# Four-layer conditional transformer: from the second layer on, attention outputs are packed and normalised where they lie, with ones beside each head's values and a partition shuffle, in place of a transpose there and a transpose back

### Which function is being tuned?

```python
def _attend(q, k, v):
    attn = jnp.einsum('bhnd,bhsd->bhns', q, k) * SCALE
    attn = jax.nn.softmax(attn, axis=-1)
    o = jnp.einsum('bhns,bhsd->bhnd', attn, v)
    B, _, N, _ = q.shape
    return o.transpose(0, 2, 1, 3).reshape(B, N, D)
...
xm = _ln(x) * (1.0 + sc_sa) + sh_sa
qkv = (xm @ qkv_w + qkv_b).reshape(B, N, 3, H, HD)
...
x = x + g_sa * (_attend(q, k, v) @ sa_proj_w + sa_proj_b)
xn = _ln(x)
q = _heads(xn @ q_w + q_b)
kv = (context @ kv_w + kv_b).reshape(B, S, 2, H, HD)
...
x = x + (_attend(q, k, v) @ ca_proj_w + ca_proj_b)
xm = _ln(x) * (1.0 + sc_ff) + sh_ff
h = jax.nn.gelu(xm @ fc1_w + fc1_b, approximate=True)
x = x + g_ff * (h @ fc2_w + fc2_b)
```

### Which lines change?

For layers 2 to 4 (`packed(l)`, 96 of the 128 units) `out_turn`, `out_back` and `ot` are gone. The buffer of values is filled with ones, and even heads' values go into columns 0 to 15 of their 32, odd heads' into columns 16 to 31, so that `V` writes, for each head, 16 rows of values and 16 rows of its sum. `o` (ScalarE) copies both halves of the bank, swapped and scaled by the parity mask; `on` (VectorE) adds the other parity from PSUM, which gives packed values and packed sums, shuffles the sums by 16 partitions, takes the reciprocal of all 128x256 of them and multiplies. In layer 4 GpSimd does the multiplication (`nm`). The value bias is added when the values are copied (`ve`). In all layers `oT` has two buffers, and the tables `ORDER`, `SPANS` and `TRANSFERS` are written anew for the steps that are there; of these tables one line of each side is shown.

```diff
-SPANS = (1, PAIRS, 2 * PAIRS, 3 * PAIRS, N - 2)
+SPANS = (1, PAIRS - 1, PAIRS, 2 * PAIRS, 3 * PAIRS - 1, 3 * PAIRS, N - 2)
...
 ORDER = {
...
-        """t.X5-1 t.X6-1 out_proj.S1+0 t.X7-1 v.S0+1 V.X1-1 S.S0+1 out_turn.X1-1 x_turn.X0+0 k.X0+0 out_back.X1-1
...
+        """k.S0+1 V.S1+0 out_proj.X0-1 down.M0-2 out_proj.S1+0 S.S0+1 t.X4-1 t.X5-1 t.X6-1 t.X7-1 v.S0+1 V.X1-1
...
 }
...
+def packed(l):
+    return l > 0
 def applies(kind, l, a, i, j):
 
     cfg = LAYER[l]
     topk = cfg["topk"] and a == X
     if kind in ("rest", "xe", "mask"):
         return topk
+    if kind in ("out_turn", "out_back", "ot"):
+        return not packed(l)
+    if kind == "nm":
+        return cfg["rope"]
+    if kind == "w_bv":
+        return j == PAIRS - 1 and l == 1
...
+UNIT_NO = {unit: n for n, unit in enumerate(UNITS)}
+ALIKE_BEFORE = {}
+for _packed in (False, True):
+    _alike = [unit for unit in UNITS if packed(unit[0] // PAIRS) == _packed]
+    ALIKE_BEFORE.update(zip(_alike[1:], _alike))
...
-        oT = sb("oT", [P, KC, T])
+        oT = sb("oT", [P, 2, KC, T])
+        bv = sb("bv", [P, 2, C])
...
+        packs = arena[:, at_rows:at_rows + 2 * C].rearrange("p (k n) -> p k n", k=2)
+        sums = arena[:, at_rows + 2 * C:at_rows + 3 * C]
...
+        def rows_free(engine, g, a, i):
+            n = UNIT_NO[g, a, i]
+            if n >= 2:
+                wait(engine, "out_proj", *UNITS[n - 2])
...
-            nc.gpsimd.memset(vaug[:, :, :, :, :].rearrange("p a s h x -> p (a s h x)"), 0.0).then_inc(s_zero, 1)
-            pool.wait_ge(s_zero, 1)
-            for a in range(2):
-                for q in range(2):
-                    nc.gpsimd.memset(vaug[:, a, q, :, D:D + 1], 1.0).then_inc(s_zero, 1)
+            nc.gpsimd.memset(vaug[:, :, :, :, :].rearrange("p a s h x -> p (a s h x)"), 1.0).then_inc(s_ones, 1)
...
+                elif kind == "nm":
+                    wait(pool, "on", g, a, i)
+                    rows_free(pool, g, a, i)
+                    nc.gpsimd.tensor_tensor(oT[:, UNIT_NO[g, a, i] % 2, :, :].rearrange("p c t -> p (c t)"), packs[:, 0, :], sums,
+                                            ALU.mult).then_inc(s["nm"], 1)
...
                 elif kind == "o":
                     wait(act, "V", g, a, i)
-                    u = UNIT_BEFORE.get((g, a, i))
+                    u = ALIKE_BEFORE.get((g, a, i))
+                    if packed(l):
+                        if u is not None:
+                            wait(act, "on", *u)
+                        for k in range(2):
+                            ins = nc.scalar.activation(odd[:, k, :], work_bank(("V", g, a, i))[:, (1 - k) * C:(2 - k) * C], ACT.Copy,
+                                                       scale=parity[:, 1:2])
+                        ins.then_inc(s["o"], 1)
+                        return
                     if u is not None:
                         wait(act, "out_turn", *u)
                     nc.scalar.activation(outT[:, :, :].rearrange("p g t -> p (g t)"), work_bank(("V", g, a, i))[:, :], ACT.Copy)\
                         .then_inc(s["o"], 1)
                 elif kind == "ot":
-                    u = UNIT_BEFORE.get((g, a, i))
-                    if u is not None:
-                        wait(act, "out_proj", *u)
+                    rows_free(act, g, a, i)
+                    to = oT[:, UNIT_NO[g, a, i] % 2, :, :]
                     if cfg["bias"]:
                         col = b0 + (B_V if a == S else B_XV)
                         for c in range(KC):
-                            ins = nc.scalar.activation(oT[:, c, :], src[:, c * T:(c + 1) * T], ACT.Identity,
+                            ins = nc.scalar.activation(to[:, c, :], src[:, c * T:(c + 1) * T], ACT.Identity,
                                                        bias=biasT[:, col + c:col + c + 1])
                     else:
-                        ins = nc.scalar.activation(oT[:, :, :].rearrange("p c t -> p (c t)"), src[:, 0:KC * T], ACT.Copy)
+                        ins = nc.scalar.activation(to.rearrange("p c t -> p (c t)"), src[:, 0:KC * T], ACT.Copy)
                     ins.then_inc(s["ot"], 1)
...
-                    for q in range(2):
-                        ins = nc.vector.tensor_copy(vaug[:, a, q, :, 0:D],
-                                                    src[:, q * C:(q + 1) * C].rearrange("p (h d) -> p h d", h=H))
+                    src = work_bank(("v", g, a, 0))[:, :].rearrange("p (s c e d) -> p e s c d", s=2, e=2, d=D)
+                    dst = vaug[:, a, :, :, :].rearrange("p s (c e) x -> p e s c x", e=2)
+                    biased = packed(l) and cfg["bias"]
+                    if biased:
+                        dve.wait_ge(s_w[f"bv{a}"], 16 * l)
+                    for e in range(2):
+                        to = dst[:, e, :, :, e * D:(e + 1) * D]
+                        if biased:
+                            bias = bv[:, a, :].rearrange("p (c e d) -> p e c d", e=2, d=D)[:, e, :, :]
+                            ins = nc.vector.tensor_tensor(to, src[:, e, :, :, :],
+                                                          bias.unsqueeze(1).to_broadcast([P, 2, H // 2, D]), ALU.add)
+                        else:
+                            ins = nc.vector.tensor_copy(to, src[:, e, :, :, :])
                     ins.then_inc(s["ve"], 1)
...
+                elif kind == "on" and packed(l):
+                    wait(dve, "o", g, a, i)
+                    u = ALIKE_BEFORE.get((g, a, i))
+                    if u is not None and applies("nm", u[0] // PAIRS, u[1], u[2], 0):
+                        wait(dve, "nm", *u)
+                    both = work_bank(("V", g, a, i))[:, :].rearrange("p (k n) -> p k n", k=2)
+                    link(nc.vector.scalar_tensor_tensor(packs, both, parity[:, 0:1], odd, ALU.mult, ALU.add))
+                    link(nc.vector.stream_shuffle(sums, packs[:, 1, :], [(p + D) % 32 for p in range(32)]))
+                    if applies("nm", l, a, i, j):
+                        nc.vector.reciprocal(sums, sums).then_inc(s["on"], 1)
+                    else:
+                        link(nc.vector.reciprocal(sums, sums))
+                        rows_free(dve, g, a, i)
+                        nc.vector.tensor_tensor(oT[:, UNIT_NO[g, a, i] % 2, :, :].rearrange("p c t -> p (c t)"), packs[:, 0, :],
+                                                sums, ALU.mult).then_inc(s["on"], 1)
                 elif kind == "on":
                     wait(dve, "out_turn", g, a, i)
-                    u = UNIT_BEFORE.get((g, a, i))
+                    u = ALIKE_BEFORE.get((g, a, i))
                     if u is not None:
                         wait(dve, "out_back", *u)
-                    src = work_bank(("out_turn", g, a, i))[:, :].rearrange("p (h x) -> p h x", x=DP)
-                    link(nc.vector.reciprocal(rsum[:, :], src[:, :, D]))
-                    nc.vector.tensor_tensor(on[:, :, :], src[:, :, 0:D], rsum[:, :].unsqueeze(2).to_broadcast([P, H, D]),
+                    src = work_bank(("out_turn", g, a, i))[:, :]
+                    total = src[:, D:2 * C - D].rearrange("p (e n) -> p e n", e=2)[:, :, 0:C - D:DP]
+                    link(nc.vector.reciprocal(rsum[:, :].rearrange("p (e n) -> p e n", e=2), total))
+                    values = bass.AP(tensor=src.tensor, offset=src.offset, ap=[src.ap[0], [C + D, 2], [DP, H // 2], [1, D]])
+                    nc.vector.tensor_tensor(on[:, :, :].rearrange("p (n e) d -> p e n d", e=2), values,
+                                            rsum[:, :].rearrange("p (e n) -> p e n", e=2).unsqueeze(3).to_broadcast([P, 2, H // 2, D]),
                                             ALU.mult).then_inc(s["on"], 1)
...
-                    for h in range(H):
-                        n, q = divmod(h, HG)
-                        r, m = h % 8 // 2, h % 2 + 2 * (h // 8)
-                        ins = mm(dst[q * DP:(q + 1) * DP, n * T:(n + 1) * T], vaug[:, a, i, h, :], probT[:, r, m, :],
-                                 start=True, stop=True)
-                        if n == HG - 1:
-                            ins.then_inc(s["V"], 1)
+                    for n in range(HG):
+                        for q in range(R):
+                            e, c = divmod(n, KC)
+                            ins = mm(dst[q * DP:(q + 1) * DP, n * T:(n + 1) * T], vaug[:, a, i, 8 * c + 2 * q + e, :],
+                                     probT[:, q, e + 2 * c, :], start=True, stop=True)
+                            if n == HG - 1:
+                                ins.then_inc(s["V"], 1)
...
-                    wait(pe, "ot", g, a, i)
+                    wait(pe, "nm" if applies("nm", l, a, i, j) else "on" if packed(l) else "ot", g, a, i)
                     at = W_COL["so" if a == S else "xo"]
                     for c in range(KC):
-                        ins = mm(dst[:, 0:C], oT[:, c, :], wa[:, c, at:at + C], start=c == 0, stop=c == KC - 1)
```

(111 more changed lines are left out.)

124 lines of the change are left out of this document (30 added, 94 removed), and 4 rows, old and new, of the table ORDER.

### What does the profiler show before the change?

The page is one execution under the profiler, slowest core; times in us unless marked ns, Lnnn a source line. Parts: engine busy times, 40 slices in busy tenths (PEclk is TensorE's granted clock), DMA queues, the critical chain, the costliest instruction groups (busy, mean ns, idle before and its releaser), DMA issues.

```text
span 1749.0 us, 39705 instructions
## 1 busy us (share of the span) xinstructions
PE 1674.0 (96%) x13963; PEld 1380.5 (79%) x13963; DVE 1297.9 (74%) x3810; ACT 1222.1 (70%) x2648; POOL 531.8 (30%) x724
## 2 busy tenths in 40 slices
PE   5789999999998999999999999999999999999998
PEld 2557778778876888888888888888888888888876
DVE  2788999999998667666666666666677887777862
ACT  2557777878776777677777776766666777777663
POOL 1344555555546222211222222221112222222110
PEclk9989999999999999999999999999999999999999
DMA  8200111221110020000101110000100010000000
GB/s 300 85 22 21 58 33 54 74 76 61 44 44 22 17 67 19 20 13 19 34 25 35 53 43 19 13 19 14 31 25 26 16 56 13 13 13 7 8 13 13
DMA packets 54777, 67.41 MB, mean 39 GB/s; under 512 B 3644, under 2 KB 45880, under 8 KB 54312
## 3 DMA queue, kind: packets, MB, share of 16 engines
q1 hardware_dynamic: 54432, 64.85, 11.7%
q10 hardware_dynamic: 152, 0.04, 0.0%
HBM read 56.27 MB, written 8.60 MB: 37 GB/s over the span
## 4 chain that ended last, share of the span: by engine, by line
PE 79%; DVE 12%; issue 4%; ACT 3%; SPq 1%; DMA 0%; POOL 0%; ACTq 0%; DVEq 0%; POOLq 0%
PE bank L1316 14%; PE bank L1276 11%; PE bank L1245 11%; PE bank L1327 10%; PE bank L1265 7%; PE bank L1242 6%; PE bank L1286 6%; PE bank L1306 5%; PE bank L1175 2%; DVE arena L1008 2%; PE bank L1293 2%; DVE arena L1021 2%; DVE top L1004 2%; DVE top L1018 2%; PE bank L1298 1%
## 5 line engine op out<-in xcount | busy, mean ns | idle before, releaser
L1095 DVE TENSOR_REDUCE mx<-bank 128x4 f32<-128x512 f32 x448 | 305.3, 682 | 110.0 <-PE bank L1265 110.0
L930 ACT ACTIVATE arena<-bank 128x512 f32<-128x512 f32 x448 | 253.6, 601 | 109.7 <-PE bank L1276 98.2
L1099 DVE TENSOR_TENSOR arena<-bank,mx 128x512 f32<-128x512 f32 x448 | 309.9, 692 | 16.5 <-PE bank L1276 1.2
L1316 PE MATMUL bank<-arena,wm 128*128 128x256 f32 x1280 | 302.1, 381 | 0.2 <-ACT arena L827 0.2
L1276 PE MATMUL bank<-const,arena 128*128 128x128 f32 x2048 | 290.5, 277 | 6.0 <-DVE xr L1033 1.8
L1276 PEld LDWEIGHTS bank<-const,arena 128*128 128x128 f32 x2048 | 235.2, 142 | 58.3 <-issue 35.3
L1316 PEld LDWEIGHTS bank<-arena,wm 128*128 128x128 f32 x1280 | 233.6, 190 | 32.9 <-issue 5.7
L1245 PE MATMUL bank<-arena,wa 128*128 128x256 f32 x1024 | 246.3, 384 | 1.5 <-ACT arena L827 1.3
L708 POOL TENSOR_TENSOR vare<-mv,const 128x2 f32<-128x2 f32 x104 | 20.3, 195 | 727.2 <-DVE mv L1060 727.2
L1327 PE MATMUL bank<-wm,arena 128*128 128x256 f32 x1024 | 232.1, 380 | 5.9 <-ACT arena L896 4.7
L1327 PEld LDWEIGHTS bank<-wm,arena 128*128 128x128 f32 x1024 | 191.0, 190 | 31.9 <-ACT arena L896 5.9
(11 more groups left out here) (88 smaller groups left out, 2436.9 us busy)
## 6 DMA issues: line engine op xcount, KB each, us to landing
arena<-mods_dram SPq DMA_DIRECT2D x56, 256.0 KB, 3.2
arena<-in_ctx_dram SPq DMA_DIRECT2D x16, 256.0 KB, 2.8
arena<-cT_dram SPq DMA_DIRECT2D x16, 256.0 KB, 2.6
wm<-in_L_xcond_w_ada_dram SPq DMA_DIRECT2D x4, 512.0 KB, 6.1
xr<-in_x_dram SPq DMA_DIRECT2D x8, 256.0 KB, 7.8
wm<-in_L_xcond_w_m_dram SPq DMA_DIRECT2D x1, 2048.0 KB, 7.5
cT_dram<-arena SPq DMA_DIRECT2D x8, 256.0 KB, 2.0
wa_dram<-arena SPq DMA_DIRECT2D x8, 256.0 KB, 2.9
```

The lines of the kernel that those rows point to most:

```text
L930: nc.scalar.activation(p, src[:, :], ACT.Exp, scale=SCALE).then_inc(s["e"], 1)
L1095: link(nc.vector.tensor_reduce(mx[:, r, :], sc, AX.X, ALU.max))
L1099: nc.vector.tensor_tensor(prob[:, r, :, :], sc, mx[:, r, :].unsqueeze(2).to_broadcast([P, HG, T]), ALU.subtract).then_inc(s["c"], 1)
L1316: ins = mm(dst[:, q * 2 * T:(q + 1) * 2 * T], w1[:, c, col:col + P], hT[:, M, c, :, :].rearrange("p s t -> p (s t)"), start=c == 0, stop=c ...
```

### What were the times without the change?

| quantity | before |
| --- | --- |
| median of 3 runs | 1752.69 us (1749.83 to 1753.32) |
| profiled execution | 1751.21 us, span 1749.0 us |
| PE (matmul) busy | 1674.0 us, 96% |
| DVE busy | 1297.9 us, 74% |
| ACT busy | 1222.1 us, 70% |
| POOL busy | 531.8 us, 30% |
| chain that ended last | PE 79%, DVE 12%, issue 4%, ACT 3% |
| transposes of `out_turn` (L1293) | 512, 78.4 us busy |
| transposes of `out_back` (L1298) | 256, 51.0 us busy |
| reciprocal of a unit's sums, 128x16 (L1109) | 248 ns each |

### What was predicted before the run?

TensorE was taken as the bound from the second layer on, with VectorE still below it: 1752.7 - 63 (transposes removed) + 7 (waits on VectorE) = 1697 us, expected between 1676 and 1722.

### What happened to the run time?

The edit cost 2.9% of the run time.

| | before | after |
| --- | --- | --- |
| median | 1753.01 us (1749.83 to 1753.79, 4 runs) | 1803.34 us (1798.78 to 1804.31, 4 runs) |
| ratio after to before | | 1.0286 (95%: 1.0264 to 1.0307) |
| span of the profiled execution | 1749.0 us | 1797.0 us |
| PE busy | 1674.0 us, 96% | 1634.9 us, 91% |
| DVE busy | 1297.9 us, 74% | 1530.1 us, 85% |

A forecast was written before the change was run, and what follows sets the result against it.

The forecast's parts named there:

- 1298 + 118 = 1416 us of the forecast: VectorE, whole kernel: 118 us added over layers two to four to the 1297.9 us it was busy before.
- VectorE's sum: Normalisation, per unit: combination 0.75 us, shuffle, reciprocal and multiplication about 0.43 us each, against some 0.67 us before.
- cost only 7 us: Time given back for TensorE's waits on VectorE, above all near the last pairs: 7 us.
- 1.4 us a unit: VectorE's added work in layers two and three, taken as about 40 us per 400 us; 0.95 us in the last.
- The named way to lose: Last three layers: reciprocal of 2 us makes VectorE the bound, its steps holding TensorE's banks; about 1775 us; slower: chance 0.04.
- Six transposes a unit: TensorE's stream in 96 units: four of the turn give 0.44 us, two of the turn back 0.22 us.
- 63 was forecast: TensorE's whole gain from the transposes taken out: 0.66 us a unit over 96 units, 63 us in all.

The follow-up runs named there:

- Taking the middle step away altogether: The changed kernel with nothing between shuffle and multiplication, neither reciprocal nor the multiplication put in its place: 1713.09 us, ratio 0.9785 to the kernel before.

### Why was the prediction wrong?

**The main cause: one instruction was taken at a quarter of its price.** The forecast priced a reciprocal over 128x256 like a multiplication, 0.43 us; it takes 1.753 us. It runs once in each of 96 units, 127 us in all that the forecast did not have (VectorE was busy 1530 us, against the 1298 + 118 = 1416 us of the forecast). With a multiplication in its place, everything else kept, VectorE is 1413.6 us busy, as reckoned, and the kernel takes 1718.57 us: 0.9825 of the time before, against 1.0286 with the reciprocal. That one term is the difference between a gain of 31 us and a loss of 50. The step that failed is this term of VectorE's sum, and with it the conclusion that VectorE stays far enough below TensorE to cost only 7 us. (A small slip lies beside it: a stretch of 400 us has 33 units, so 1.4 us a unit is 46 us there and not 40. It is not what failed: with the multiplication VectorE is 82% busy in the second and third layers, and TensorE full.)

**Where the time sits.** In the changed kernel between 600 and 1300 us TensorE is busy 670 us and VectorE 619, so neither is full, and a pair takes 48.5 us. TensorE waits 29.6 us there, 29.3 of it for the instruction right behind the reciprocal: 11.4 in the projection, which needs the result, and 17.9 in transposes that need the PSUM bank which the normalisation still holds. With the multiplication TensorE is busy 698.9 of 700 and a pair takes 45.7 us. Late values and a late bank are not needed for the loss: with the multiplication in place and a reciprocal of the same size right behind the hand-over, where both are given on 1.3 us earlier, the time was 1817 us, and TensorE waited most for the subtraction behind that reciprocal. VectorE works through a fixed list; in the changed kernel each block of the normalisation is 3.4 us in which it can't prepare the next scores, and TensorE goes through a fixed list too and stands still. How much of the 81 us the late values and the late bank add was not separated. Nor does it take the new lists: the kernel before, with only a reciprocal of the same size added to each of the 96 units, took 1821 us, 4% more than without, while VectorE was 81% busy. Adding busy times and finding 80% was not proof of room, and the share alone doesn't tell the cost: between 600 and 1300 us VectorE was 86% busy with the reciprocal over half the columns (953 ns), and a pair lost 0.4 us against the multiplication; in the kernel before with the added reciprocal it was 79% busy, and a pair lost 1.4 us. With half the reciprocal the change still gained, at 0.9928 of the time before; with the whole it lost.

**What the trace before could have told.** These are groups of VectorE in the kernel before (busy us, mean ns of one, idle before):

```profile
L1099 DVE TENSOR_TENSOR arena<-bank,mx 128x512 f32<-128x512 f32 x448 | 309.9, 692 | 16.5 <-PE bank L1276 1.2
L1109 DVE RECIPROCAL rsum<-bank 128x16 f32<-128x16 f32 x128 | 31.8, 248 | 48.9 <-PE bank L1293 48.7
```

The subtraction of 512 columns took 692 ns and the multiplication of 256 took 425 ns, both from PSUM, so 1.04 ns a column and some 158 ns besides. The reciprocal over 16 columns took 248 ns; at 1.04 ns a column it should have taken 175. The 90 ns above the fixed part are 5.6 ns a column, and 256 columns come to about 1.6 us as an estimate from these rows. The forecast took the 248 ns as the cost of a short instruction and the slope from other operations. The new layout makes this worse by its nature: with tokens on partitions a unit's 16 sums a token are 16 columns, while in the packed layout each sum stands 16 times, on the partitions of its head, and every partition has 256 columns.

**The named way to lose was the right one, for the most part.** It was said that a reciprocal of 2 us would make VectorE the bound, that its steps would hold the banks that TensorE waits for, and that this would give about 1775 us. The reciprocal took 1.75 us and the banks were held as said (17.9 of the 29.6 us of waits), but VectorE did not become the bound: it was busy 354 of 400 us in the third layer. And the time was 1803 us, so even that sentence was mild. Its low chance was not backed by any row: the price was an open question that one division would have settled.

**TensorE's share was nearly right.** Six transposes a unit were reckoned at 0.66 us, so 2.64 us for the four units of a pair of sequences. With the multiplication in the place of the reciprocal a pair of the second and third layers takes 3.0 us less than before (45.7 against 48.7, 45.3 against 48.3).

**A second miss, of some 25 us.** Even with the multiplication the kernel takes 1722 us in the terms of the first comparison (0.9825 of 1753), not 1697. The starts of the normalisation in the traces tell where. (The profiled execution with the multiplication took 1723.46 us, 5 us over the median, so the places are good to some 5 us.) Against the kernel before, the second layer's first unit is 19 us late (570 against 551); by the third layer's first unit it is 12 us ahead, where 21 was forecast; by the last layer's first it is 30 ahead, and by the very last unit only 34, where 63 was forecast. So some 9 us are missing by the end of the second layer, another 3 in the third and 17 in the last, where a pair takes 47.2 us against 48.2 before and not 45.5. The 9 us are already lost at the second pair of the second layer (it starts at 625 against 615.5 us), and what is missing in the third layer is in its last two pairs; the pairs between take 3 us less each, as they should. So the loss sits where one layer passes into the next, and in the last layer. Taking the middle step away altogether gave some 7 us of it back, most of it in the last layer (46.5 us a pair). Whether VectorE's other new steps hold part of the rest there, and which step of the new lists holds it where layers meet, was not tried, and stays open. The 7 us that the forecast gave back for waits are used up by the end alone, where the last unit is followed by 36.7 us against 30.2.

**How much is the last layer.** With the multiplication in the last layer alone the ratio was 1.0089, so that layer's third of the units carries 34 of the 81 us. In the changed kernel it is the only one of the three in which a pair takes longer than before (51.5 against 48.2 us); the two others lose nearly the whole gain of TensorE instead (48.5 and 48.0 us a pair, against 48.7 and 48.3 before and 45.7 and 45.3 with the multiplication).

### What carries over to other kernels?

Price an operation by its own rows: take the fixed part from a neighbour with two widths, and divide the rest by the columns of the one row there is. A new layout that moves a dimension from the columns to the partitions changes how many elements each partition works through, and an operation as dear by the column as this reciprocal pays for each copy. Where engines go through fixed lists, a long instruction on an engine that is 80% busy can cost time long before that engine is full, and the busy share doesn't say how much; test the room by adding a dummy load of that length to the old kernel. When a step is made longer, look also at what it holds until its end, here a PSUM bank that it read only at its start.

### What did the runs show of the hardware that was not expected?

- Reciprocal on VectorE: 248, 953 and 1753 ns for 16, 128 and 256 columns, 6.25 ns a column between the last two; a multiplication from SBUF takes 424 ns for 256 and 693 for 512 (medians in the changed kernel), 1.05 ns a column. That is about six times. The Trainium skill, page "VectorE: DVE Perf Modes", section "First, the fixed hardware budget", says that the reciprocal runs as an iterative divide with a repeat count of 8. That it is iterative fits these rows; eight times the multiplication's 1.05 ns would be 8.4 ns a column as an estimate from that page, and the measured 6.25 decides.
- After an idle stretch TensorE's clock fell. In the changed kernel (timeline of PE, start, us, engine, line):

```profile
1649.24 1.99 PE L1344 MATMUL bank<-arena,wa 128*128 128x256 f32 x8
...
1656.28 3.66 PE L1344 MATMUL bank<-arena,wa 128*128 128x256 f32 x8 [4.17 <-DVE arena L1192]
```

The same eight matmuls took 1.99 us before and 3.66 us after a wait of 4.17 us for VectorE. Of the stretch from 1656.3 to 1660 us:

```profile
1656.30:1660.00 3.70, 3.70 (x10) 2.88 (x11) 3.60 (x6) 0.03 (x1) 0.73 (x1) 0.54 0.00 0
```

The granted clock was 0.54, so nearly all of them ran at the lower of its two levels, 1.2 and not 2.4 GHz. This wait cost 1.7 us more than its own length.
- A multiplication on VectorE with both inputs in SBUF stood behind a running GpSimd instruction until that had ended. In the kernel with the multiplication in the place of the reciprocal, its mean over 128x256 is 522 ns in the last layer and 435 ns in the two layers before, but the median is 426 and 425 ns. Seven of the 96 began while GpSimd's rotation (L801) ran, as here:

```profile
1450.73 1.29 POOL L801 TENSOR_TENSOR arena<-arena,const 128x512 f32<-128x512 f32 x1 [6.36 <-ACT arena L940]
1451.26 1.04 DVE L1192 TENSOR_TENSOR arena<-arena 128x256 f32<-128x256 f32 x1
```

Each of the seven ended 0.28 us after that rotation, whether it took 449 or 1052 ns; the other 89 took at most 427 ns. The shuffle, with one input, kept its time: seven in the last layer began while a GpSimd instruction with two inputs ran, and took at most 445 ns, with a mean of 438 over all.
